# A transformer block's prologue, run by halves of the tokens

## The edit

The roots of x are made for each half of the tokens by itself, the second half's with intermediate values in PSUM. Of the first half's four tiles VectorE scales two and ScalarE two; ScalarE scales all of the second half. Each tile is turned once and both forms of h read the same bank, ScalarE first. The bias of queries and keys comes in one transfer and is placed by four copies; a first exponential stands ahead of the silu's. The modulation weights come in two transfers, and transfers behind them wait for the second half of x. Products of value tiles, the bias of y and the first projection of the next pair stand at other places, the projection `qk_product(1)` inside group 0, and short products whose results nothing reads (`fill`) stand in TensorE's waits.

```diff
-        x_banks = [psum[:, 2, :], psum[:, 3, :]], [psum[:, 0, :], psum[:, 1, :]]
-        late_mods = psum[:, 2, :]
-        first_max = psum[:, 6, :]
+        late_mods, ybias_bank = psum[:, 7, :], psum[:, 6, :]
+        first_max = psum[:, 7, :]
         f_banks = [[psum[:, 0, :], psum[:, 1, :]], [psum[:, 3, :], psum[:, 4, :]]]
-        small = psum[:, 0, 0:8 * IT]
+        small, x_small = psum[:, 0, 0:8 * IT], psum[:, 4, 0:8 * IT]
         y_late = [psum[:, 3, :], psum[:, 4, :]]
         late_den = ps_misc[:, 0:2 * IT]
         tw_bank = psum[:, 5, 0:P]
         warm_bank = psum[:, 5, :]
 
+        def x_bank(q, i):
+
+            return psum[:, i, 0:2 * P] if q == 0 else psum[:, 6, i * 2 * P:(i + 1) * 2 * P]
+
         def scores(j):
 
             return psum[:, 2 + j % 2 * 2:4 + j % 2 * 2, :]
 
         def v_bank(j):
 
-            return psum[:, (2 if j < IT else 6) + j % 2, :]
+            return psum[:, 7 if j < 2 else j if j < IT else 6 + j % 2, :]
 
         def qk_bank(p, k):
 
-            return psum[:, 4 + k, :] if p == 0 else psum[:, 6 + k, :] if (p, k) in LATER[:EARLY] else ps_misc
+            return psum[:, 2 + k % 2, :] if p == 0 else psum[:, 6 + k, :] if (p, k) in LATER[:EARLY] else ps_misc
...
-            sp.dma_start(wmod_sb[:], wmod).then_inc(wmod_landed, 16)
+            sp.dma_start(wmod_sb[:, FIRST_MODS], wmod[:, FIRST_MODS]).then_inc(wmod_landed, 16)
+            sp.wait_ge(x_landed[1], 16)
+            sp.dma_start(wmod_sb[:, LAST_MODS], wmod[:, LAST_MODS]).then_inc(wmod2_landed, 16)
...
+            first_low(0)
+            wait(pool, h_made, 3)
+            wait(pool, h_hi_made, 3)
             G.tensor_tensor(h_lo[:, tokens_at(1)], h_raw[:, tokens_at(1)], h_hi[:, tokens_at(1)].bitcast(F32), ALU.subtract).then_inc(h_lo_made[1], 1)
-            for i in range(2):
-                first_low(i)
+            first_low(1)
             weights_low(2)
...
-            for to, of, first in ((bias_k, 1, 0), (bias_k, 0, 1), (bias_q, 0, 0), (bias_q, 1, 1)):
-                act.dma_start(to[head_rows(first), :], b_qk[head_rows(of), first::2], allow_slow_non_contiguous=True).then_inc(bias_landed, 16)
-
+            act.dma_start(bqk_sb[:], b_qk).then_inc(bias_landed, 16)
+
+            act.wait_ge(ident_made, 1)
+            A.activation(late_rden[:, 0:1], ident[:, 0:1], ACT.Exp)
             act.wait_ge(c_landed, 16)
             A.activation(sig[:], cT[:], ACT.Exp, scale=-1.0).then_inc(silu_exp, 1)
 
+            def place_bias():
+                act.wait_ge(bias_landed, 16)
+                for to, of, first in ((bias_k, 1, 0), (bias_k, 0, 1), (bias_q, 0, 0), (bias_q, 1, 1)):
+                    A.copy(to[head_rows(first), :], bqk_sb[head_rows(of), first::2]).then_inc(bias_made, 1)
+
             def split_w(i):
                 A.copy(w_hi[:, W_PARTS[i]], w_stage[:, W_PARTS[i]]).then_inc(w_hi_made, 1)
 
             def h_high(q):
 
-                wait(act, x_turned, q + 1)
                 wait(act, mod_made, 1)
-                A.activation(h_hi[:, tokens_at(q)], x_banks[0][q], ACT.Identity, scale=modT[:, CA:CA + 1], bias=modT[:, SA:SA + 1]).then_inc(h_hi_made, 1)
+                for at, bank in (((half_at(0, 0), x_bank(0, 0)), (half_at(0, 1), x_bank(0, 1))) if q == 0 else ((tokens_at(1), psum[:, 6, :]),)):
+                    wait(act, x_turned, 4 if q == 1 else 1 if at == half_at(0, 0) else 2)
+                    A.activation(h_hi[:, at], bank, ACT.Identity, scale=modT[:, CA:CA + 1], bias=modT[:, SA:SA + 1]).then_inc(h_hi_made, 1)
...
+            def scaled_rows(q):
+
+                wait(act, x_scaled, q + 1)
+                for k in range(2 if q == 0 else 0, IT):
+                    t = q * IT + k
+                    A.activation(xn[:, t, :], x_sb[:, t, :], ACT.Identity, scale=norm_x[q].rs[:, k:k + 1], bias=norm_x[q].rt[:, k:k + 1]).then_inc(xn2nd_made, 1)
+
+            scaled_rows(0)
             act.wait_ge(wqk_landed, 48)
             split_w(0)
+            h_high(0)
+            place_bias()
             act.wait_ge(wv_landed, 16)
             split_w(1)
-            act.wait_ge(x_scaled, 1)
-            for k in range(IT, JT):
-                A.activation(xn[:, k, :], x_sb[:, k, :], ACT.Identity, scale=norm_x.rs[:, k:k + 1], bias=norm_x.rt[:, k:k + 1]).then_inc(xn2nd_made, 1)
-            for q in range(HALVES):
-                h_high(q)
-            act.wait_ge(bias_landed, 64)
+            wait(act, bias_made, 4)
             first_high(0)
             full(0)
             full(1)
+            scaled_rows(1)
+            h_high(1)
+            v_copy(0)
             act.wait_ge(wrest_landed, 48)
             split_w(2)
             first_high(2)
             first_high(3)
-            for i in range(2, 4):
-                full(i)
-            for i in range(EARLY):
-                for j in range(2 * i, 2 * i + 2):
-                    v_copy(j)
-                make_high(i)
-                full(4 + i)
+            full(2)
+            full(3)
+            for j in range(1, IT):
+                v_copy(j)
+            make_high(0)
+            full(4)
...
+                    if j == 0:
+                        make_high(1)
+                        full(5)
...
-                moments(norm_x, x_sb[:, tiles_at(q), :], q * IT)
-
-
+            def x_moments(q, first, n):
+                moments(norm_x[q], x_sb[:, q * IT + first:q * IT + first + n, :], first, n)
+
+            def x_scale(q):
+                norm = norm_x[q]
+                own.settle()
+                V.scalar_tensor_tensor(out=norm.rt[:], in0=norm.mv[:, :, 0], scalar=-1.0, in1=norm.rs[:], op0=ALU.mult, op1=ALU.mult).then_inc(x_scaled, 1)
+
+            dve.wait_ge(x_landed[0], 16)
+            x_moments(0, 0, IT)
             for stage in range(STAGES):
-                inverse_std(norm_x, stage)
+                inverse_std(norm_x[0], stage)
...
+            x_scale(0)
+            wait(dve, x_scaled, 1)
+            for k in range(2):
+                V.tensor_scalar(xn[:, k, :], x_sb[:, k, :], norm_x[0].rs[:, k:k + 1], norm_x[0].rt[:, k:k + 1], ALU.mult, ALU.add).then_inc(xn1st_made, 1)
             dve.wait_ge(mod_mm, 1)
             own.did(V.tensor_copy(modT[:, SA:GA], ps_misc[:, 0:GA]))
             own.settle()
             V.tensor_scalar(modT[:, CA:CA + 1], modT[:, CA:CA + 1], 1.0, None, ALU.add).then_inc(mod_made, 1)
+            dve.wait_ge(x_landed[1], 16)
+            x_moments(1, 0, 2)
 
             def make_h(q):
-                wait(dve, x_turned, q + 1)
                 wait(dve, mod_made, 1)
-                V.tensor_scalar(h_raw[:, tokens_at(q)], x_banks[1][q], modT[:, CA:CA + 1], modT[:, SA:SA + 1], ALU.mult, ALU.add).then_inc(h_made, 1)
+                for at, bank in (((half_at(0, 0), x_bank(0, 0)), (half_at(0, 1), x_bank(0, 1))) if q == 0 else ((tokens_at(1), psum[:, 6, :]),)):
+                    wait(dve, h_hi_made, 3 if q == 1 else 1 if at == half_at(0, 0) else 2)
+                    V.tensor_scalar(h_raw[:, at], bank, modT[:, CA:CA + 1], modT[:, SA:SA + 1], ALU.mult, ALU.add).then_inc(h_made, 1)
...
+            wait(dve, h_made, 2)
             V.tensor_tensor(h_lo[:, tokens_at(0)], h_raw[:, tokens_at(0)], h_hi[:, tokens_at(0)].bitcast(F32), ALU.subtract).then_inc(h_lo_made[0], 1)
-            make_h(1)
-            dve.wait_ge(bias_landed, 64)
+            x_moments(1, 2, 2)
+            inverse_std_psum(norm_x[1], 0)
+            wait(dve, bias_made, 4)
             first_high(1)
+            for stage in range(1, STAGES):
+                inverse_std_psum(norm_x[1], stage)
+            x_scale(1)
             for r in range(JT):
                 row_max(r)
-                if r == 1:
+                if r == 0:
+                    dve.wait_ge(mod_mm, 2)
+                    V.tensor_copy(modT[:, GA:MODS], late_mods[:, 0:MODS - GA]).then_inc(mods_made, 1)
+                if r == 5:
                     dve.wait_ge(ybias_mm, 1)
                     dve.wait_ge(vecs_landed, 16)
-                    own.did(V.tensor_copy(modT[:, GA:MODS], late_mods[:, 0:MODS - GA]))
-                    V.tensor_tensor(y_bias[:], late_mods[:, MODS:MODS + 1], vecs[:, 0:1], ALU.add).then_inc(ybias_made, 1)
+                    V.tensor_tensor(y_bias[:], ybias_bank[:, 0:1], vecs[:, 0:1], ALU.add).then_inc(ybias_made, 1)
+                if r == 1:
+                    make_h(1)
...
+            def x_turn(q, i):
+                for k in range(2):
+                    if q == 0:
+                        wait(pe, (xn1st_made, xn2nd_made)[i], k + 1)
+                    else:
+                        wait(pe, xn2nd_made, 2 + i * 2 + k + 1)
+                    mm = T.transpose(x_bank(q, i)[:, k * P:(k + 1) * P], xn[:, q * IT + i * 2 + k, :], ident[:])
                 mm.then_inc(x_turned, 1)
...
+            def fill(bank, n, tile=0):
+
+                for _ in range(n):
+                    T.matmul(psum[:, bank, tile * P:(tile + 1) * P], ident[:], ident[:], start=True, stop=True)
+
```

(148 more changed lines are left out.)

## The program it belongs to

```python
mod = (silu(c) @ wmod).reshape(8, 6, 1, -1)          # c: 8 x 128
sa, ca, ga, sb, cb, gb = (mod[:, i] for i in range(6))   # ga, gb are then kept off zero
h = layernorm(x) * (1 + ca) + sa                     # x: 8 x 1024 x 128
qk = (h @ W_qk + b_qk).reshape(b, s, 8, 64, 2)       # 8 heads of 64
q, k = qk[..., 0], qk[..., 1]
v = (h @ W_v + b_v).reshape(b, s, 8, 64)
attn = softmax(einsum('bihd,bjhd->bhij', q, k) * 64 ** -0.5)
y = layernorm(einsum('bhij,bjhd->bihd', attn, v).reshape(b, s, 512) @ W_out + b_out, gamma, beta)
x = x + ga * (y + h) * 2 ** -0.5
h = layernorm(x) * (1 + cb) + sb
x = x + gb * (h @ W_lin.T + b_lin + lora_of_top_2_experts(h))
```

## The kernel as it stood

| | us |
|---|---|
| median of 3 runs (lowest, highest) | 231.46 (229.57, 238.17) |
| the profiled execution | 230.8 |
| its span on the slowest core, core 6 (all cores 225.1 to 229.0) | 229.0 |
| TensorE matmul busy in the span | 213.5 (93%) |
| VectorE busy | 167.9 (73%) |
| GpSimd busy | 162.1 (71%) |
| ScalarE busy | 101.2 (44%) |

### Its profile

One profiled execution on the slowest core, in us unless ns is written; L12 is line 12 of the kernel. 1 busy time (PEld: TensorE's weight loads), 2 busy tenths in 40 slices (PEclk: granted clock), 3 DMA queues, 4 the chain that ended last, 5 costly groups with the idle time before them and its releaser, 6 DMA issues.

```text
span 229.0 us, 3292 instructions; the slowest of 8 cores (225.1 to 229.0 us)
## 1 busy us (share of the span) xinstructions
PE 213.5 (93%) x1176; PEld 112.2 (49%) x1176; DVE 167.9 (73%) x354; ACT 101.2 (44%) x135; POOL 162.1 (71%) x91
## 2 busy tenths in 40 slices
PE   7389999899999999999999899999999999999982
PEld 3177455545555554555444444554555434446441
DVE  1674987585898768766877987577959599169995
ACT  0457546644544565256433533453354445432210
POOL 4037644189869979795979779989988999992022
PEclk9958999999999999999999999999999999999998
DMA  5920000000000000000000000000000000000002
GB/s 110 217 44 0 0 1 3 0 3 2 0 0 3 0 1 0 4 0 0 3 1 0 0 3 1 0 1 3 1 0 0 4 1 0 3 0 1 0 0 92
DMA packets 5295, 2.88 MB, mean 13 GB/s; under 512 B 2920, under 2 KB 4768, under 8 KB 5280
## 3 DMA queue, kind: packets, MB, share of 16 engines
q1 hardware_dynamic: 3616, 2.55, 4.5%
q10 hardware_dynamic: 1664, 0.14, 0.6%
HBM read 2.13 MB, written 0.52 MB: 12 GB/s over the span
## 4 chain that ended last, share of the span: by engine, by line
PE 77%; DVE 17%; DMA 3%; issue 2%; ACT 0%; SPq 0%; DVEq 0%
PE psum L1121 25%; PE psum L1102 17%; PE psum L1074 8%; PE psum L1111 5%; DVE mx L762 5%; PE psum L1135 3%; PE psum L1029 3%; DMA x_sb<-in_x 3%; PE psum L1129 2%; PE psum L1030 2%; PE psum L1036 1%; PE psum L1046 1%; PE psum L1023 1%; DVE q_lo L754 1%; DVE wfb L733 1%
## 5 line engine op out<-in xcount | busy, mean ns | idle before, releaser
L437 POOL TENSOR_TENSOR prob_sum<-prob_sum,probs 128x1024 f32<-128x1024 f32 x46 | 109.6, 2382 | 24.1 <-ACT probs L531 20.2
L762 DVE TENSOR_REDUCE mx<-psum 128x2 f32<-128x1024 f32 x64 | 78.0, 1222 | 30.2 <-PE psum L1074 29.4
L531 ACT ACTIVATE probs<-psum 128x1024 f32<-128x1024 f32 x64 | 62.5, 1024 | 69.3 <-PE psum L1111 68.8
L1121 PE MATMUL psum<-probs,v 128*64 128x512 f32 x256 | 62.2, 605 | 0.0
L1121 PEld LDWEIGHTS psum<-probs,v 128*64 128x64 f32 x256 | 15.4, 136 | 30.7 <-issue 24.5
L1074 PE MATMUL psum<-k_hi,q_hi 64*128 64x512 f32 x128 | 29.3, 454 | 0.9 <-DVE mx L762 0.9
L1102 PE MATMUL psum<-q_hi,k_hi 64*128 64x512 f32 x128 | 25.9, 400 | 0.5 <-DVE mx L762 0.5
L779 DVE RECIPROCAL rden<-den_sb 128x128 f32<-128x128 f32 x28 | 25.9, 935 | 0.0
L1102 PE MATMUL psum<-q_hi,k_lo 64*128 64x512 f32 x128 | 25.3, 390 | 0.0
L1102 PE MATMUL psum<-q_lo,k_hi 64*128 64x512 f32 x128 | 25.3, 390 | 0.0
L1111 PE MATMUL psum<-m_rows,minus 64*128 64x512 f32 x128 | 25.3, 388 | 0.0
(11 more groups left out here) (204 smaller groups left out, 240.5 us busy)
## 6 DMA issues: line engine op xcount, KB each, us to landing
x_sb<-in_x SPq DMA_DIRECT2D x2, 256.0 KB, 4.9
wmod_sb<-in_wmod SPq DMA_DIRECT2D x1, 384.0 KB, 7.0
w_stage<-in_w_v SPq DMA_DIRECT2D x1, 256.0 KB, 8.0
wo_sb<-in_w_out SPq DMA_DIRECT2D x1, 256.0 KB, 8.1
out<-x2b SPq DMA_DIRECT2D x2, 128.0 KB, 1.8
out<-w_stage SPq DMA_DIRECT2D x2, 128.0 KB, 1.9
m_rows<-mT SPq DMA_DIRECT2D x14, 2.0 KB
w_stage<-in_w_qk SPq DMA_DIRECT2D x1, 192.0 KB, 6.0
```

What stands on the lines that cost most here:

```text
L437: G.tensor_tensor(total, so_far, probs[(n * JT + t) % RING][:], ALU.add).then_inc(summed, 1)
L531: A.activation(probs[j % RING][:], scores(j).rearrange("p k n -> p (k n)"), ACT.Exp, scale=SCALE).then_inc(exp_done, 1)
L762: V.tensor_reduce(mx2[:, i % 2, :, i // 2], rows_banks(r), AX, ALU.max).then_inc(rows_max, 1)
L1121: mm = T.matmul(ps_o[head * DH:(head + 1) * DH, :], v[:, t, h * DH:(h + 1) * DH], probs[j % RING][:, head * BANK:(head + 1) * BANK], start ...
```

## Expected

The prediction took TensorE as the limit from about 44 us, and before that a chain of small steps, then VectorE. Gaining 4.1 us and giving back 1 made 3.1 us off 230.8; it forecast 228.0 us, range 224.8 to 230.8.

## Timing with the edit

The edit saved 1.1% of the run time.

The changed kernel takes 228.28 us by the median of 10 runs (227.7 to 230.1), against 231.43 us for 10 runs of the kernel before (which now include the three of the table above). The ratio is 0.9891, with a 95% interval of [0.9854, 0.9927]: 1.1% faster. The span of the slowest core goes from 229.0 to 225.9 us.

A forecast was written before the change was run, and what follows sets the result against it.

The forecast's parts named there:

- starting from the first half of x: Prologue: moments of the first half at 4.31 us, not 7.47, so a chain for it alone starts 3.2 us earlier.
- First row product at 13.7 us, 6.7 earlier: End of the prologue's chain of small steps: first row product at about 13.7 us instead of 20.38.
- Row product five at 22.3 and joined maxima at 27.3 us: Second half's keys, then VectorE's row maxima: joined maxima at about 27.3 us against 31.45, 4.1 us gained.
- One us given back in group 0: Moved query product (0.9 us) and its two ScalarE copies in group 0: together 1 us lost, rather less if waits cover it.
- The sum of 3.1 us: Whole kernel: 3.1 us off 230.8 in the profiled execution, and as much off the median.
- The way to a slower kernel: Half clock through the row products and group 0 stalled on ScalarE: over 4 us back, about 233 us; slower by over 2%: 0.05.

## Afterwards

### Why the prediction was right, and where its reasons were not

**The main cause.** The time, 231.43 us before and 228.28 after, is that of the slowest of eight cores, and the change takes away its lag; it does not make a good core faster. With both kernels run on one chip the slowest core went from 229.70 to 226.30 us, the fastest from 224.60 to 224.85. Two parts of the change are both needed for it: the unread products (short matmuls whose results nothing reads) and the loads (the bias in one transfer, the modulation weights in two, later transfers held back behind x, an early exponential). With the unread products taken out of the changed kernel it took 231.3 us, and with its loads put back to the old ones 231.81, against 228.3 with both; the ratios to the kernel before, run beside them, were 0.9956 [0.9903, 1.001] and 0.9995 [0.995, 1.004], where the whole change has 0.9891 [0.9854, 0.9927]. The first and the last of these intervals just overlap; of the times themselves, ten without the unread products lie at 229.3 to 232.6 us and ten of the whole change at 227.7 to 230.1. The unread products keep TensorE at the upper of its two levels, 2.4 GHz: the granted clock was 1.00 from 8 to 30 us on all eight cores with them, 0.50 to 0.74 between 14 and 20 us on all eight with these products alone taken out, and 0.60 to 0.85 at its lowest on seven of eight before the change. The Trainium skill, in "TensorE: Matmul & The Clock Gate", Part 1 (What's actually happening), says that the throttled level is the default and that activity releases it; the traces agree as far as they go: on the slowest core of the kernel before TensorE stood idle for 3.5 us up to the modulation products at 10.53 us, and 0.50 was granted from 14 to 18 us.

**The halves.** The prediction put its gain down to starting from the first half of x. That was not shown. On the core of the kernel before that never lost the clock, core 5, the whole change brought the first row product 3.57 us earlier (16.39 to 12.82), the joined maxima 0.90 (27.53 to 26.63) and the end of its span 0.3: from the first row product to the joined maxima the changed kernel takes 13.8 us on every core, where that core had taken 11.14, since the row products of the second half now wait for their keys. With all tokens at once, the new loads and a few unread products, five executions took 228.9 to 231.8 us, with a median of 229.15, so about 0.9 us by the medians is left for the halves and the new order of products. That this is more than nothing is not shown: when that kernel was run a second time its ratio to the kernel before had the interval [0.9853, 1.0079], which holds both 1 and the changed kernel's 0.9891. With all tokens at once and the loads alone a core that kept the clock ended at 223.6 us, earlier than any core of the changed kernel, but only four of eight kept it. What the halves may give is seen in the clock: with all tokens at once and few unread products two cores of eight lost it in one trace and four in another, and with many such products, which held the clock on seven of eight cores, the kernel took 234.8 us, since no waits covered them. In the order by halves TensorE has waits that take them: in the changed kernel the earliest joined maxima stood at 26.55 us with unread products and at 26.66 without. That the order by halves matters for this alone is a reading that fits the runs and was not tested: none had halves without the new order of products, and none had all tokens at once with a number of unread products between the few and the many.

**Step by step.** The forecast was 228.0 us; 228.28 was measured.

- First row product at 13.7 us, 6.7 earlier: 14.07 on the slowest core, 6.24 us earlier by the timelines. The reason given, moments of the first half at 4.31 instead of 7.47 us, paid only 1.67: on that core the half landed later, and its moments began at 5.80. From the moments to the first row product it is 8.27 us instead of 12.91, and the clock, for which the prediction counted nothing in this step, is part of that: on core 5 of the kernel before, at 1.00, these steps took 10.54 us, measured from the moments of the second half. Two misses cancelled.
- Row product five at 22.3 and joined maxima at 27.3 us: 22.63 and 27.89. VectorE waited 0.89 us for h and 0.98 us for that row product. So 3.56 us were gained there, not 4.1.
- One us given back in group 0, the first column steps and what stands between them, by a moved query product: 0.42 (13.55 us from joined maxima to the first product with v, 13.13 before). The product fell into a wait of TensorE for VectorE that had been 0.45 us, and the wait for the value copies stayed at 0.59.
- The sum of 3.1 us, these gains less what is given back: the span of the slowest core fell by 3.1. Over paired runs the ratio makes it 1.1%, or 2.5 us.
- The way to a slower kernel, TensorE left at half clock by too short products, did not come about.

**The step whose reason failed** is the one before the sum: the rows of one core, the slowest, were read as the kernel. That the sum came out is in part luck: what it counted as a gain of the halves was that core's lag, a late x (moments of the second half at 7.47 us, 5.85 on core 5) and a lost clock, and the loads and the unread products took it away. By that sum core 5 of the same trace should have gained 3.1 us as well. It had its first row product at 16.39 us with a clock of 1.00, and its span went from 225.1 to 224.8 us.

### What to carry to other kernels

Where the time is that of the slowest core, set the profile's slowest core beside its fastest before costing a change: what the fastest already does without the change is not the change's to give. A change that starts a chain earlier must have all its inputs earlier, also the small ones: here an exponential behind a queue of slow transfers, late weights and a collision that came with them took back all of it (a ratio of 0.9995 to the kernel before). Products that keep the clock must fit into waits that are there; beyond them they are paid in full (seven took 1.73 us).

### What the runs showed of the hardware

- **Transfers of single elements.** The four bias transfers of 1 KB took 6.2 (two of them) and 8.0 us (the others) to land, by the medians, and kept ScalarE's queue issuing until 7.16 us; the one transfer of 4 KB landed in 5.1 us after an issue of 0.45 us. The packets of that queue fell from 1664 to 720. Together they hold 1024 single elements; the one transfer has 128 rows.
- **VectorE beside GpSimd.** The low part of h, 128x512 from two inputs in SBUF, took 0.69 us on all eight cores of the changed kernel, and 1.72 or 1.73 us on all eight when, with the old loads, GpSimd's 1.28 us subtraction had begun 0.1 us before. About 1 us of what the old loads cost is this collision and not the transfers; on core 4 with the old loads the first row product came 1.78 us behind the end of VectorE's operation, as on the slowest core of the changed kernel (1.80), so none of it was hidden. In the changed kernel ScalarE's four bias copies stand ahead of the split that GpSimd waits for; that they alone keep the two apart was not tested. The Trainium skill, in "SBUF — State Buffer", Who interferes with whom, says that a VectorE instruction with two inputs in SBUF contends with a GpSimd instruction that reads SBUF, because its second input comes through a read interface that the two share. The traces agree: on that core VectorE's operation ended at 15.18 us, 0.55 us behind GpSimd's 14.63, so that most of its own 0.69 us came after it.
- **The clock differs from core to core of one execution.** With the same program, the granted clock between 20 and 30 us was 0.54 on one core and 1.00 on another. Near the end of the changed kernel, from 206 to 212 us, it was 0.52 on one core and 1.00 on four; the first had joined its maxima 1.31 us before the slowest core and ended with it at 225.9 us. Why the clock fell there is open.
